# Regions of five batches instead of four, one weight transfer, and a last group stored in three parts

**Profiler page.** How to read it: one execution, slowest core, us unless ns; L and a number is a source line. 1 busy time by engine, 2 the same in 40 slices (tenths; PEclk the granted TensorE clock), 3 DMA queues, 4 the chain that set the end, 5 groups by cost and what they waited for, 6 DMA issues and landing times.

```text
span 323.0 us, 2004 instructions
## 1 busy us (share of the span) xinstructions
PE 256.2 (79%) x642; PEld 117.3 (36%) x643; DVE 176.4 (55%) x195; POOL 18.0 (6%) x72
## 2 busy tenths in 40 slices
PE   0069999989996987949699694987969499696960
PEld 0034444434442433424244342433424144242420
DVE  2506776757673574716637463572747447364660
POOL 0010000101010000000000000000000000000000
PEclk9999999999999899979979998897999989799995
DMA  7999999999999999999999999999999999999997
GB/s 306 465 398 455 446 398 394 448 455 395 446 450 402 446 446 410 442 446 410 438 450 414 434 450 418 430 450 418 430 450 422 426 450 422 426 446 430 420 416 312
DMA packets 5468, 137.39 MB, mean 425 GB/s; under 512 B 601, under 2 KB 730, under 8 KB 730
## 3 DMA queue, kind: packets, MB, share of 16 engines
q1 hardware_dynamic: 2592, 70.26, 50.8%
q10 hardware_dynamic: 2874, 67.11, 48.2%
HBM read 70.26 MB, written 67.11 MB: 425 GB/s over the span
## 4 chain that ended last, share of the span: by engine, by line
DMA 60%; PE 34%; DVE 2%; issue 1%; SPq 0%
PE ps_x L149 32%; DMA xs<-x 31%; DMA out<-xs 30%; PE ps_ab L135 2%; DVE xs L191 2%; SPq L84 0%; SPq L82 0%
## 5 line engine op out<-in xcount | busy, mean ns | idle before, releaser
L149 PE MATMUL ps_x<-xs,m 128*128 128x512 f32 x512 | 245.7, 625 | 30.9 <-DMA xs<-x 30.9
L191 DVE TENSOR_TENSOR xs<-ps_x,xs 128x1024 f32<-128x1024 f32 x128 | 156.8, 1225 | 125.7 <-PE ps_x L149 125.7
L149 PEld LDWEIGHTS ps_x<-xs,m 128*128 128x128 f32 x512 | 97.7, 201 | 133.8 <-issue 88.8
L135 PE MATMUL ps_ab<-w_sb,aT 128*128 x130 | 27.2, 291 | 24.9 <-POOL aT L109 17.1
L135 PEld LDWEIGHTS ps_ab<-w_sb,aT 128*128 128x128 f32 x130 | 23.8, 193 | 59.8 <-issue 59.8
L109 POOL COPY aT<-w0T_sb 128x128 f32 x65 | 17.3, 296 | 282.5 <-DVE m L185 267.3
L185 DVE TENSOR_TENSOR m<-ps_ab,ident 128x128 f32<-128x128 f32 x65 | 18.3, 281 | 2.9 <-PE ps_ab L135 2.9
L180 DVE TENSOR_TENSOR w0T_sb<-ident,w0T_sb 128x4096 f32<-128x4096 f32 x1 | 4.4, 4426 | 2.5 <-DMA w0T_sb<-w 2.5
L180 DVE TENSOR_TENSOR w_sb<-ident,w_sb 128x2048 f32<-128x2048 f32 x1 | 2.3, 2293 | 5.9 <-DMA w_sb<-w 5.9
L100 POOL TENSOR_SCALAR_AFFINE_SELECT ident<-ident 128x128 f32<-128x128 f32 x1 | 0.3, 295 | 0.2 <-POOL ident L98 0.2
L98 POOL MEMSET ident<- 128x128 f32 x1 | 0.2, 205 | 0.3 <-POOLq L251 0.3
## 6 DMA issues: line engine op xcount, KB each, us to landing
xs<-x SPq DMA_DIRECT2D x16, 4096.0 KB, 26.7
out<-xs ACTq DMA_DIRECT2D x14, 4096.0 KB, 33.2
out<-xs ACTq DMA_DIRECT2D x4, 1024.0 KB, 11.4
out<-xs ACTq DMA_DIRECT2D x1, 3968.0 KB, 17.5
w0T_sb<-w SPq DMA_DIRECT2D x1, 2048.0 KB, 9.4
w_sb<-w SPq DMA_DIRECT2D x1, 1024.0 KB, 5.0
out<-xs ACTq DMA_DIRECT2D x1, 123.0 KB
idx_sb<-idx ACTq DMA_DIRECT2D x1, 0.7 KB
```

What stands on the lines that cost most here:

```text
L135: return nc.tensor.matmul(ps_ab[:, k % 2, 0:C], aT[:, k % GROUP, :], w1_sb[:, bass.ds(condition, 1), :].rearrange("c a d -> c (a d)"), sta ...
L149: last = nc.tensor.matmul(ps_x[:, h, n * BANK:(n + 1) * BANK], m[:, s % 2, :], xs[:, s, col:col + BANK], start=True, stop=True)
L191: return nc.vector.tensor_tensor(xh, ps_x[:, h, :], xh, ALU.add)
```

**Timings so far.**

| what | value |
|---|---|
| time, median of 3 runs (lowest, highest) | 324.24 us (324.22, 324.29) |
| the profiled execution: its own time, its span | 324.25 us, 323.0 us |
| TensorE matmul busy | 256.2 us (79%) |
| VectorE busy | 176.4 us (55%) |
| GpSimd busy | 18.0 us (6%) |
| mean granted TensorE clock | 0.952 of full speed |
| moved by DMA | 137.39 MB in 5468 packets, mean 425 GB/s |
| adding the identity to the 16 and to the 32 weights | 2.3 us and 4.4 us on VectorE |
| one load of 4096 KB, median from issue to landing | 26.7 us |
| one store of 4096 KB, median from issue to landing | 33.2 us |

**Computes.**

```python
w0 = L0_cond_weights[idx0]                    # (64, 128, 128), out of 32
x  = x + einsum('bct,bcd->bdt', x, w0)        # x: (64, 128, 2048) f32
w1 = L1_cond_weights[idx1]                    # (64, 128, 128), out of 16
x  = x + einsum('bct,bcd->bdt', x, w1)
```

**Change tried.** A group has five batches, so a run of x or of the output is 40 KB instead of 32 KB. There are twelve such groups and a thirteenth of four batches; the four regions take 20 batches instead of 16, the loops on TensorE and VectorE go three times over 20 batches, and the last four batches are written out behind the loops. GpSimd still picks four weights at a time. The host lays x out group by group in one flat array. The weights come in one transfer of 24 KB runs, and one VectorE instruction adds the identity to all 48. The last group is stored as two batches, then one, then one.

```diff
-    GROUP = 4
+    GROUP = 5
+    LAST = 4
+    NGROUPS = (BATCH - LAST) // GROUP + 1
+    PICKS = 4
...
+    LAST_PARTS = (0, 2, 3, 4)
...
         xs = sb("xs", [C, SLOTS, T])
-        w1_sb = sb("w1_sb", [C, S1, C])
-        w0T_sb = sb("w0T_sb", [C, S0, C])
+        w_sb = sb("w_sb", [C, S1 + S0, C])
...
+        def size(g):
+            return GROUP if g < NGROUPS - 1 else LAST
+
+        def slots_of(g):
+            s = g % GROUPS
+            return xs[:, s * GROUP:s * GROUP + size(g), :].rearrange("c g t -> c (g t)")
+
+        def run_of(dram, g):
+            begin = g * GROUP * C * T
+            return dram[begin:begin + size(g) * C * T].rearrange("(c r) -> c r", c=C)
...
-            sp.dma_start(w1_sb[:, :, :].rearrange("c s d -> c (s d)"),
-                         w[:, 0:S1, :].rearrange("c s d -> c (s d)")).then_inc(w1_in, 16)
-            sp.dma_start(w0T_sb[:, :, :].rearrange("c s d -> c (s d)"),
-                         w[:, S1:S1 + S0, :].rearrange("c s d -> c (s d)")).then_inc(w0_in, 16)
+            sp.dma_start(w_sb[:, :, :].rearrange("c s d -> c (s d)"),
+                         w.rearrange("c s d -> c (s d)")).then_inc(w_in, 16)
...
-                sp.dma_start(slots_of(s), x[g, :, :]).then_inc(x_in[s], 16)
+                sp.dma_start(slots_of(g), run_of(x, g)).then_inc(x_in[s], 16)
...
-            with pe.Fori(0, BATCH, SLOTS) as b:
+            with pe.Fori(0, TURNS * SLOTS, SLOTS) as b:
                 for s in range(SLOTS):
...
+            for s in range(LAST):
+                product_ab_behind(s, TURNS * SLOTS + s + 2, "last")
+                if s == 0:
+                    pe.wait_ge(x_in[0], loaded)
+                product_x(s)
+                pe.reg_add(count, count, 1)
...
-            dve.wait_ge(w1_in, 16)
-            add_ident(w1_sb, S1).then_inc(w1_ident, 1)
-            dve.wait_ge(w0_in, 16)
-            add_ident(w0T_sb, S0).then_inc(w0_ident, 1)
+            dve.wait_ge(w_in, 16)
+            nc.vector.tensor_tensor(w_sb[:, :, :], ident[:, :].unsqueeze(1).to_broadcast([C, S1 + S0, C]),
+                                    w_sb[:, :, :], ALU.add).then_inc(w_ident, 1)
...
-            for n in range(GROUP):
-                b = BATCH - GROUP + n
-                act.wait_ge(half1_added, b + 5)
-                act.dma_start(out[NGROUPS - 1, :, n * T:(n + 1) * T],
-                              xs[:, b % SLOTS, :]).then_inc(x_out_last, 16)
+            g = NGROUPS - 1
+            for low, high in zip(LAST_PARTS, LAST_PARTS[1:]):
+                act.wait_ge(half1_added, g * GROUP + high + 4)
+                act.dma_start(run_of(out, g)[:, low * T:high * T],
+                              slots_of(g)[:, low * T:high * T]).then_inc(x_out_last, 16)
```

More of the change, by code:

```diff
@@ L36, in cond_resid_kernel @@
     TURNS = NGROUPS // GROUPS
+    LAST_PARTS = (0, 2, 3, 4)
     SIDE = 256
     SIDE_ROWS = (0, 123, C)
-    assert C == 128 and HALF == 2 * BANK and NGROUPS == TURNS * GROUPS
+    assert C == 128 and HALF == 2 * BANK and NGROUPS == TURNS * GROUPS + 1 and SLOTS % PICKS == 0
+    assert BATCH == TURNS * SLOTS + LAST and LAST == PICKS
     ctx = ExitStack()
@@ L49, in cond_resid_kernel @@
         xs = sb("xs", [C, SLOTS, T])
-        w1_sb = sb("w1_sb", [C, S1, C])
-        w0T_sb = sb("w0T_sb", [C, S0, C])
+        w_sb = sb("w_sb", [C, S1 + S0, C])
+        w1_sb = w_sb[:, 0:S1, :]
+        w0T_sb = w_sb[:, S1:S1 + S0, :]
         idx_sb = sb("idx_sb", [1, 2, BATCH + 21], idx.dtype)
         ident = sb("ident", [C, C])
-        aT = sb("aT", [C, GROUP, C])
+        aT = sb("aT", [C, PICKS, C])
         m = sb("m", [C, 2, C])
@@ L76, in cond_resid_kernel @@
         half1_added = sem("half1_added")
-        def slots_of(s):
-            return xs[:, s * GROUP:(s + 1) * GROUP, :].rearrange("c g t -> c (g t)")
+        def size(g):
[6 more added lines that the diff above has]
+            return dram[begin:begin + size(g) * C * T].rearrange("(c r) -> c r", c=C)
         def sync_program(sp):
-            sp.dma_start(w1_sb[:, :, :].rearrange("c s d -> c (s d)"),
-                         w[:, 0:S1, :].rearrange("c s d -> c (s d)")).then_inc(w1_in, 16)
-            sp.dma_start(w0T_sb[:, :, :].rearrange("c s d -> c (s d)"),
-                         w[:, S1:S1 + S0, :].rearrange("c s d -> c (s d)")).then_inc(w0_in, 16)
+            sp.dma_start(w_sb[:, :, :].rearrange("c s d -> c (s d)"),
+                         w.rearrange("c s d -> c (s d)")).then_inc(w_in, 16)
             for g in range(NGROUPS):
@@ L112, in gpsimd_program @@
             pool.wait_ge(idx_in, 16)
[L113 to L119, removed]
+            pool.wait_ge(w_ident, 1)
+            with pool.Fori(1, BATCH + 1, PICKS) as row:
+                of = load_indices(row, PICKS, "turn")
+                for k in range(0, PICKS, 2):
                     pool.wait_ge(m_done, row + k)
@@ L163, in tensor_program, with product_ab_behind @@
             product_ab(0, conditions[0]).then_inc(ab_first, 1)
-            with pe.Fori(0, BATCH, SLOTS) as b:
-                for s in range(SLOTS):
[L166 to L172, removed]
+            def product_ab_behind(s, row, name):
+                k = s % PICKS
+                if k == 0:
+                    conditions[:] = load_conditions(row, PICKS, f"{name}{s // PICKS}_")
+                pe.wait_ge(picked, count)
+                product_ab(s + 1, conditions[k])
+            with pe.Fori(0, TURNS * SLOTS, SLOTS) as b:
+                for s in range(SLOTS):
+                    product_ab_behind(s, b + (s + 2), "turn")
+                    if s % GROUP == 0:
                         pe.wait_ge(x_in[s // GROUP], loaded)
@@ L176, in tensor_program @@
                 pe.reg_add(loaded, loaded, 16)
+            for s in range(LAST):
[4 more added lines that the diff above has]
+                pe.reg_add(count, count, 1)
         def vector_program(dve):
-            def add_ident(w_sb, n):
-                return nc.vector.tensor_tensor(w_sb[:, :, :], ident[:, :].unsqueeze(1).to_broadcast([C, n, C]),
-                                               w_sb[:, :, :], ALU.add)
             def make_m(k):
@@ L197, in vector_program, with batch @@
             dve.wait_ge(ident_done, 1)
-            dve.wait_ge(w1_in, 16)
-            add_ident(w1_sb, S1).then_inc(w1_ident, 1)
-            dve.wait_ge(w0_in, 16)
-            add_ident(w0T_sb, S0).then_inc(w0_ident, 1)
+            dve.wait_ge(w_in, 16)
+            nc.vector.tensor_tensor(w_sb[:, :, :], ident[:, :].unsqueeze(1).to_broadcast([C, S1 + S0, C]),
+                                    w_sb[:, :, :], ALU.add).then_inc(w_ident, 1)
             dve.wait_ge(ab_first, 1)
             make_m(0)
+            def batch(s):
+                add_half(s, 0)
+                make_m(s + 1)
+                add_half(s, 1).then_inc(half1_added, 1)
+                dve.reg_add(count, count, 1)
             with dve.Fori(0, TURNS):
                 for s in range(SLOTS):
[L206 to L210, removed]
+                    batch(s)
+            for s in range(LAST):
+                batch(s)
         def scalar_program(act):
@@ L242 @@
     B, C, T = x.shape
-    group = 4
+    group = 5
+    x = np.asarray(x)
+    groups = [slice(b, min(b + group, B)) for b in range(0, B, group)]
     arrays = {
-        "x": np.ascontiguousarray(np.asarray(x).reshape(B // group, group, C, T).transpose(0, 2, 1, 3)
-                                  .reshape(B // group, C, group * T)),
+        "x": np.concatenate([x[g].transpose(1, 0, 2).reshape(-1) for g in groups]),
         "idx": np.pad(np.stack([np.asarray(itok_B_0_30), np.asarray(itok_B_0_15)], axis=0), ((0, 0), (1, 20))),
@@ L254 @@
     args.append(nc.dram_tensor("out", arrays["x"].shape, mybir.dt.float32, kind="ExternalOutput").ap())
-    cond_resid_kernel(nc, *args)
+    cond_resid_kernel(nc, *args, C)
     out = run_bass_kernel_spmd(nc, [arrays], core_ids=[0]).results[0]["out"]
-    return np.ascontiguousarray(out.reshape(B // group, C, group, T).transpose(0, 2, 1, 3)).reshape(B, C, T)
+    parts = np.split(out, [g.stop * C * T for g in groups[:-1]])
+    return np.concatenate([p.reshape(C, -1, T).transpose(1, 0, 2) for p in parts])
```

29 lines of the change are left out of this document (14 added, 15 removed).

**Outcome.** The changed kernel is slower by 1.7%, and its time is no longer steady. Ratios leave out runs that lie over 1.5% above a kernel's fastest; for the kernels whose times scatter more than that, medians and extremes of all runs are given instead, since the scatter is part of the finding.

What follows compares the result with a forecast made beforehand. The prediction took the 16 DMA engines to bound the kernel throughout. Savings of 0.45 us for fewer runs and 0.2 us for fewer transfers gave 324.24 - 0.65 = about 323.6 us; it predicted 323.5 us, 8 times in 10 between 321.9 and 325.0.

Steps and rivals of the forecast that it cites:

- The cost of a run: All transfers: 1,024 fewer runs, 64 per engine, at an estimated fixed 7 ns each, save 0.45 us.
- The 0.2 us more: Nine transfers fewer, each with its end packets on every engine, may save another 0.2 us.
- The step that failed: Whole kernel: time changes only through the cost of moving the same 137.39 MB, or if the engines run dry somewhere.
- a dry queue: Engines running out of work: at the start, loads keep the queue full to about 55 us; at the end, stores stay queued.
- The opposing case: 40 KB runs move slower or leave engines further apart at the end; a spread of one 1.5 us run gives 325.5 us.
- slower by over 0.2%: Outcome class for the whole kernel's time, chance 0.18; faster by over 0.2% had 0.50, within 0.2% 0.32.
- The sum of 323.6 us: Whole kernel: 324.24 us less 0.65 us saved gives about 323.6 us.
- The end of the kernel: After the last load: more stores still queued when it lands, so four batches behind it stay hidden; last store keeps its size.
- What bounds the kernel: Throughout: the 16 DMA engines, two large queues holding 99.0% of the span, at 426 to 430 GB/s; TensorE's waits are covered.

**Why the prediction was wrong.**

The forecast was 323.5 us, between 321.9 and 325.0. Measured were 329.95 us (328.57 to 331.43) beside 324.25 us.

**The main cause is the length of the runs.** The same kernel, with the same groups of five batches and the same DRAM addresses but its 40 KB runs cut into 20 KB, takes 324.93 us (324.36 to 325.25) instead of 330. With five regions of four batches, as many batches in flight but 32 KB runs, it takes 324.42 us. The other parts of the change, tried alone on groups of four, gave 324.45 us beside 324.28: nothing. Groups of five alone, with the weights and the last stores as before, gave 327.76 us, scattered from 324.57 to 329.11. Whether the remaining 2 us to the full change are the work of its other parts in the presence of 40 KB runs or only scatter stays open.

**How the runs cost the time.** With 40 KB runs the DMA engines lose time in the stretch where the first stores meet the loads that were queued ahead, about 42 to 100 us. In the five profiles with 40 KB runs 400 to 421 GB/s are moved there, in the three with 32 KB runs 425 or 426, in the one with 20 KB runs 428. Single packets of 40 KB there take up to 3.0 us where the usual one takes 1.51. Over the whole kernel, what packets took beyond the usual time of their size adds up to 4.3 us an engine in the changed kernel and to 1.7 us before. With groups of five alone the engines lost the time together: the last load landed within 2.5 us. In the full change a few fell behind: two of the 16 ended their share of the last load 5.4 and 6.1 us after the other 14, and the first and the last engine were 7.1 us apart against 2.0 us before.

**How that reached the end of the kernel.** The engines that were not late do not wait at first, because loads and stores are queued ahead (busy share 1.00 from 100 to 280 us). They wait at the end, when nothing is queued. TensorE needs the slowest engine's share of the last load, which landed at 300.9 us instead of 297.4; that is the first 3.5 us. The four batches behind it took the same 16.0 us in both kernels. The last store then needed 13.1 us from its issue instead of 9.6 us, as it ended on a few engines 5 us after most; that is the other 3.5 us. Counted by engines, the average one was busy 2.3 us longer and idle 4.7 us longer, the same 7.0 us. How it falls out differs from run to run, and one run with 40 KB runs (the small stores of 1 KB left out) took 324.15 us. That run has no profile, so that its engines stayed together is not shown.

**The cost of a run was right.** The forecast put it at 7 ns a run, 0.45 us in all. The packets give 309 ns for 8 KB, 1213 for 32 KB and 1514 for 40 KB, so 8 KB more cost 301 ns and the fixed part is 8 ns. The 0.2 us more were put on nine transfers fewer; it is eight. No time shows this gain: five regions of four batches, with 287 packets fewer than before, took 324.42 us.

**The step that failed** is that the rate stays what it is when the runs get longer, so that only the number of packets and a dry queue could change the time. The rate was read from stages with loads alone, with both, and with stores alone, all in runs of at most 32 KB, and all outside the stretch from 42 to 100 us, in which the engines of the changed kernel first came apart. The opposing case was named: longer runs moved slower, or leaving the engines apart at the end. But it was sized at one run of 1.5 us and put at 325.5 us, and the whole of "slower by over 0.2%" got a chance of 0.18. (The sum of 323.6 us and 1.5 us is 325.1, not 325.5.) The measured distance was 7.1 us in the last load and about 5 us at the end. It arose with the 4th load of x (5.9 us) and was not made up in the 225 us that followed; why not is not shown.

**The end of the kernel** is the second step that failed. The forecast said that the four batches behind the last load stay hidden under queued stores. They did not: stores ran short ahead of the landing of the last load and once more behind it. The last full group landed at 279.2 us and, five batches later, was ready to be stored at 300.5 us; the engines had little left by 297 us and idled 56% of 297 to 301 us, and a quarter of 312 to 316 us. That was a symptom: with the group stored in two parts the busy share from 297 to 301 us rose from 0.44 to 0.94, and the median was 329.07 us all the same. Leaving out the small 1 KB runs gave 328.82 us, with the engines ending apart as before. Neither is a cause on its own, as far as a scatter of 9 us lets one tell.

**What bounds the kernel** was right: DMA, at 434 GB/s from 100 to 280 us before and 431 after. The Trainium skill, "DMA: Bandwidth & Descriptors", section "Where 436 GB/s comes from", puts the ceiling of the 16 ports into SBUF at 435.2 GB/s. The trace agrees, and by that the change had little to win.

**What stays open** is why long packets throw engines out of step. The Trainium skill, "DMA: Bandwidth & Descriptors", section "Queues, rings and completion order", says that an engine takes turns between its queues packet by packet. A longer packet then holds up the other queue for longer; that would fit, but no run here shows single engines' turns, and it was not tried whether 36 KB or 48 KB runs do the same.

**What to carry to other kernels.**

This kernel, bound by DMA at its ceiling, had almost nothing to gain from runs longer than 32 KB: 8 ns saved per packet, against the risk that one of 16 engines falls behind and the whole kernel ends with it. Look at how far apart the engines land (the first to the last end packet of a load, or the last slices of the DMA row) as well as at the rate, and time such a change in several runs, for its scatter is half of the finding. Where more batches in flight are wanted, add regions and leave the run at a length that is known to be steady; here five regions of four batches kept the time (324.42 us) and won nothing.

**What was not expected of the hardware.**

- Runs of 40 KB made the time of one and the same kernel scatter from 325.3 to 333.4 us; runs of 32 and of 20 KB kept to 324.0 to 325.9 us.
- A distance between engines that had arisen by 107 us, when the 5th load of x landed (6.9 us), was still there at 300.5 us, when the last one did (7.1 us).
- The loss is not a property of every long packet: from 150 us on, 99% of the 40 KB packets of the changed kernel took within 5% of their usual 1.51 us, and groups of five alone moved 433 GB/s from 100 to 280 us.
